# Local attention: queries and keys of all tiles projected first, values behind them in two parts, and the loop's edges in another order

### Which function is being tuned?

```python
for l in range(2):
    h = shift_token(x)                       # half of the channels from the token before
    q, k, v = split(h @ wqkv[l], 3)          # 128 -> 3 x 512, 8 heads of 64
    q = l2norm(q) * q_scale[l]
    k = l2norm(k) * k_scale[l]
    q, k = rotary_xpos(q, k)
    # windows of 64 tokens; a query sees its own window and the one before
    sim = where(mask, -max, 8.0 * q @ k.T)
    o = softmax(sim) @ v
    x = x + o @ wo[l]
    h = layer_norm(shift_token(x)) * ln_g[l] + ln_b[l]
    a, g = split(h @ w1[l] + b1[l], 2)
    x = x + (a * gelu(g)) @ w2[l] + b2[l]
```

### What does the change do?

Per tile TensorE now projects 1,024 columns into two banks, three tiles in turn. The values of tiles 0 to 3 are projected behind all of that and evicted behind the last square; those of tiles 4 to 7 inside unit 0 of the loop, where filler matmuls stood, which go to unit 2. In VectorE's program two rotation steps move from before unit 0 to behind its maximum, and the first reciprocal stands ahead of unit 1's maximum. At the end, the output projections of tiles 4 and 5 go to either side of unit 16's transposes, tile 6 ahead of the feed-forward transposes, tile 7 behind them; and a layer-norm square goes ahead of the last unit's exponentials.

```diff
 GpSimd, mixed_values
                 pool.wait_ge(sem["qkT_D"], PIECES * (T // 2 * l + t // 2 + 1))
+                pool.wait_ge(sem["v_ev"], T * l + t + 1)
 ScalarE
+                def values_d(b):
+                    for t in range(TB * b, TB * b + TB):
+                        act.wait_ge(sem["v_mm"], T * l + t + 1)
+                        nc.scalar.activation(qkvD[:, t, 2 * INNER:3 * INNER], ps[:, (t + 4) % 6, :], ACT.Copy)\
+                            .then_inc(sem["v_ev"], 1)
                 for t in range(T):
                     act.wait_ge(sem["d_mm"], T * l + t + 1)
-                    k = 3 * (t % 2)
-                    nc.scalar.activation(qkvD[:, t, :], ps[:, k:k + 3, :].rearrange("p a b -> p (a b)"), ACT.Copy)\
+                    k = 2 * (t % 3)
+                    nc.scalar.activation(qkvD[:, t, 0:2 * INNER], ps[:, k:k + 2, :].rearrange("p a b -> p (a b)"), ACT.Copy)\
                         .then_inc(sem["d_ev"], 1)
...
                         if t == T - 1:
+                            values_d(0)
                             for k, (p, i) in enumerate(FIRST_PIECES):
                                 turned_qk(p, i, 1 - k % 2)
...
                 for u in range(UNITS + 2):
+                    if u == UNITS - 1:
+                        squares_d(0)
                     if u < UNITS:
...
+                    if u == 0:
+                        values_d(1)
                     if u + 5 < UNITS:
                         turned_qk((u + 5) // PIECES, (u + 5) % PIECES, u % 2)
-                    if u == UNITS - 1:
-                        squares_d(0)
 VectorE
                 rest = later_rotations()
-                next(rest)
-                next(rest)
+                def rates(U):
+                    dve.wait_ge(sem["expD"], 4 * (U + 1))
+                    c = 4 * (U % 4)
+                    if U >= 4:
+                        dve.wait_ge(sem["normD"], U - 3)
+                    free(V.reciprocal(sm("rsD", 16)[:, c:c + 4], sm("sumD", 16)[:, c:c + 4]), "ratesD")
                 for u in range(UNITS + 1):
                     U = UNITS * l + u
+                    if u == 1:
+                        rates(U - 1)
                     if u < UNITS:
...
                     next(rest, None)
                     if u == 0:
+                        next(rest)
+                        next(rest)
                         factors(1)
-                    if u >= 1:
-                        dve.wait_ge(sem["expD"], 4 * U)
-                        c = 4 * ((U - 1) % 4)
-                        if U >= 5:
-                            dve.wait_ge(sem["normD"], U - 4)
-                        free(V.reciprocal(sm("rsD", 16)[:, c:c + 4], sm("sumD", 16)[:, c:c + 4]), "ratesD")
+                    if u >= 2:
+                        rates(U - 1)
                     next(rest, None)
 TensorE
-                    if t == 1 and l:
+                    if t == 2 and l:
                         pe.wait_ge(sem["g_ev"], B * l)
-                    if t >= 2:
-                        pe.wait_ge(sem["d_ev"], T * l + t - 1)
-                    for i in range(3):
-                        ins = M(ps[:, 3 * (t % 2) + i, :], tile_T(t), w_d1[:, l, 512 * i:512 * i + 512], start=True, stop=True)
+                    if t >= 3:
+                        pe.wait_ge(sem["d_ev"], T * l + t - 2)
+                    for i in range(2):
+                        ins = M(ps[:, 2 * (t % 3) + i, :], tile_T(t), w_d1[:, l, 512 * i:512 * i + 512], start=True, stop=True)
                     ins.then_inc(sem["d_mm"], 1)
+                def values_d(t):
+                    if t < 6:
+                        pe.wait_ge(sem["d_ev"], T * l + 6 + t // 2)
+                    else:
+                        pe.wait_ge(sem["v_ev"], T * l + t - 5)
+                    M(ps[:, (t + 4) % 6, :], tile_T(t), w_d1[:, l, 1024:1536], start=True, stop=True).then_inc(sem["v_mm"], 1)
+                for t in range(TB):
+                    values_d(t)
...
                     if k == 1:
-                        pe.wait_ge(sem["d_ev"], T * l + T - 1)
+                        pe.wait_ge(sem["v_ev"], T * l + TB)
...
                         s_d(u)
                         if u == 0:
+                            for t in range(TB, T):
+                                values_d(t)
+                        if u == 1:
+                            pe.wait_ge(sem["v_ev"], T * (l + 1))
+                        if u == 2:
                             keep_busy(8)
+                    if u == UNITS:
+                        pe.wait_ge(sem["expD"], 4 * (U - 1))
+                        project_o(TB, late_o(TB))
                     if 2 <= u < UNITS + 2:
                         ... transposes of unit u - 2
+                    if u == UNITS:
+                        project_o(TB + 1, late_o(TB + 1))
                     if u >= 3:
                         ... pv_d(t, u - 3)
-                    if u > UNITS:
-                        if u == UNITS + 1:
-                            pe.wait_ge(sem["expD"], 4 * (U - 2))
-                        else:
-                            turn_e(0)
-                        for t in range(2 * u - 2 * UNITS + 2, 2 * u - 2 * UNITS + 4):
-                            project_o(t, ps[:, 0, P * (t - TB):P * (t - TB) + P])
+                project_o(TB + 2, late_o(TB + 2))
+                turn_e(0)
+                project_o(TB + 3, late_o(TB + 3))
```

More of the change, by code:

```diff
@@ L287, in projected_o, with late_o @@
             return ps[:, (6, 7, 0, 6)[t], 256:256 + P]
+        def late_o(t):
+            return ps[:, 0, P * (t - TB):P * (t - TB) + P]
         def shifted_d(b):
```

### What did one profiled run look like?

One profiled execution on the slowest core, in us unless ns is written; L12 is line 12 of the kernel. 1 busy time (PEld: TensorE's weight loads), 2 busy tenths in 40 slices (PEclk: granted clock), 3 DMA queues, 4 the chain that ended last, 5 costly groups with the idle time before them and its releaser, 6 DMA issues.

```text
span 774.1 us, 13306 instructions
## 1 busy us (share of the span) xinstructions
PE 626.8 (81%) x4818; PEld 378.4 (49%) x4818; DVE 544.9 (70%) x1123; ACT 501.2 (65%) x1189; POOL 236.1 (31%) x237
## 2 busy tenths in 40 slices
PE   7579987686688988985898978778688889677986
PEld 3322223264255655662655545454467655355754
DVE  7784326737899988958877777649984556977554
ACT  5459997654577877842567657739468547758752
POOL 5030006003388977983200000000154300035410
PEclk9769997899755555577579999989679899969989
DMA  9400000000000000000000000000000000000000
GB/s 283 158 1 1 1 1 1 0 1 0 1 2 1 1 1 1 1 2 0 1 1 2 1 1 2 2 0 1 0 2 2 2 1 0 1 1 2 3 1 27
DMA packets 9204, 9.88 MB, mean 13 GB/s; under 512 B 2890, under 2 KB 7988, under 8 KB 9012
## 3 DMA queue, kind: packets, MB, share of 16 engines
q1 hardware_dynamic: 9140, 9.04, 3.6%
HBM read 8.51 MB, written 0.52 MB: 12 GB/s over the span
## 4 chain that ended last, share of the span: by engine, by line
PE 44%; DVE 34%; ACT 11%; issue 8%; POOL 1%; DMA 1%; ACTq 0%; DVEq 0%; POOLq 0%
PE ps L1452 5%; PE ps L1712 4%; DVE s_nmB L1095 4%; PE ps L1615 4%; PE ps L1695 3%; ACT arena L578 3%; PE ps L1732 3%; PE ps L1523 2%; PE ps L1806 2%; PE ps L1602 2%; PE ps L1495 2%; PE ps L1917 2%; DVE s_nmD L1366 2%; PE ps L1854 2%; PE ps L1440 2%
## 5 line engine op out<-in xcount | busy, mean ns | idle before, releaser
L422 POOL TENSOR_SCALAR arena<-arena,s_rB,s_zpu 128x512 uint8<-128x512 f32 x128 | 116.0, 944 | 34.7 <-DVE s_rB L1068 33.9
L616 ACT ACTIVATE arena<-ps,s_nmB 128x512 f32<-128x512 f32 x128 | 86.6, 683 | 31.4 <-DVE s_nmB L1095 30.8
L638 ACT ACTIVATE arena<-ps,s_nmx 128x512 f32<-128x512 f32 (+3 forms) x128 | 60.7, 527 | 50.1 <-DVE s_nmx L1193 49.7
L1095 DVE TENSOR_REDUCE s_nmB<-ps 128x2 f32<-128x1024 f32 x64 | 77.3, 1217 | 6.6 <-PE ps L1602 6.2
L456 POOL COPY arena<-arena 64x512 f32<-64x512 f32 x16 | 12.4, 773 | 217.5 <-PE ps L1799 215.6
L1188 DVE TENSOR_REDUCE s_nmx<-ps 128x1 f32<-128x512 f32 (+3 forms) x128 | 56.6, 483 | 21.4 <-PE ps L1698 20.9
L578 ACT ACTIVATE arena<-ps 128x1024 f32<-128x1024 f32 x64 | 60.9, 1026 | 6.9 <-PE ps L1507 6.8
L1458 PE MATMUL ps<-ones 128*128 128x512 f16 x150 | 44.2, 446 | 24.0 <-ACT s_rn L569 3.6
L1615 PE MATMUL ps<-cst,arena 128*128 128x128 f32 x256 | 61.0, 417 | 1.7 <-POOL arena L422 0.8
L1615 PEld LDWEIGHTS ps<-cst,arena 128*128 128x128 f32 x256 | 48.8, 218 | 14.7 <-POOL arena L422 8.2
L1602 PE MATMUL ps<-staged 8*128 8x512 f16 x128 | 45.8, 580 | 12.4 <-ACT arena L616 11.5
(11 more groups left out here) (337 smaller groups left out, 1508.0 us busy)
## 6 DMA issues: line engine op xcount, KB each, us to landing
w_d<-in_wqkv SPq DMA_DIRECT2D x2, 768.0 KB
vec<-in_vec SPq DMA_DIRECT2D x1, 1200.0 KB, 10.5
vec<-in_vec SPq DMA_DIRECT2D x1, 960.0 KB, 8.1
w_h<-in_w SPq DMA_DIRECT2D x2, 341.0 KB
x_tok<-in_x SPq DMA_DIRECT2D x1, 512.0 KB, 3.9
arena<-in_w_f SPq DMA_DIRECT2D x2, 256.0 KB, 7.8
rope<-in_rope SPq DMA_DIRECT2D x1, 512.0 KB, 8.9
w_do<-in_wo SPq DMA_DIRECT2D x2, 256.0 KB
```

Source lines behind the costliest of these rows:

```text
L422: nc.gpsimd.tensor_scalar(u8[:, n % 4, j // 2, :, 2 * (j % 2)], prob[:, n % 2, j * 512:j * 512 + 512], sm("rB", 8)[:, c:c + 1], sm("zpu", ...
L616: nc.scalar.activation(prob[:, n % 2, j * 512:j * 512 + 512], ps[:, j, :], ACT.Exp, bias=sm("nmB", 8)[:, c:c + 1], accum_out=sm("sumB", 8) ...
L638: nc.scalar.activation(probC[:, n % 2, at(qt):at(qt) + w], ps[:, bank, col:col + w], ACT.Exp, bias=nmx[:, TB * b + qt, h:h + 1]).then_inc( ...
L1095: free(V.tensor_reduce(sm("nmB", 8)[:, c:c + 2], ps[:, 2 * half:2 * half + 2, :], X, ALU.max, negate=True), "maxB")
```

### How fast was the old version?

| what | value |
|---|---|
| time, median of 3 runs | 777.06 us (776.28 to 779.78) |
| profiled execution, its own time | 775.85 us |
| span of the profile | 774.1 us |
| TensorE matmul busy | 626.8 us (81%) |
| VectorE busy | 544.9 us (70%) |
| ScalarE busy | 501.2 us (65%) |
| GpSimd busy | 236.1 us (31%) |
| chain that ended last: TensorE, VectorE, ScalarE, issue | 44%, 34%, 11%, 8% |
| mean granted TensorE clock, share of full | 0.817 |

### What happened to the run time?

New time over old: 0.9843, so faster.

The changed kernel takes 763.43 us (median of 4 runs, 762.39 to 764.35) against 776.67 us for the kernel before in the same comparison: a ratio of 0.9843, 95% interval 0.9821 to 0.9864, so 13.2 us less by the medians (10.6 to 13.9 us by the interval).

What follows compares the result with a forecast made beforehand. ScalarE was taken to pace each layer's front, with VectorE running gapless behind it and carrying the early loop. 2 x (2.5 front + 1.3 loop's end) = 7.6 us off 777.06 gave 769.5 us, range 764.5 to 774.5.

Steps and rivals of the forecast that it cites:

- the end of the loop: Loop's end: two output projections go into TensorE's idle time and a square ahead of the exponentials; 1.3 us per layer.
- The 2.94 us for two projections: Loop's end: of four output projections TensorE does in the open, the first two take 2.94 us.
- The front: Each layer's opening: narrower evictions on ScalarE bring the fourth square and VectorE's run earlier; 2.5 us per layer carried.
- its terms, 1.7 and 0.8 us: Front: four evictions 0.42 us shorter each give 1.7 us; TensorE hands over the first tile about 0.8 us sooner.
- 2.3 for the second maximum: Front: the second row maximum moves by only about 2.3 us, since the rotation must end before TensorE turns the queries.
- Order in VectorE's program: Two rotation steps (1.22 and 1.4 us) leave the first maximum's way; the second maximum gains nothing from that.
- the first maximum come 4.9 us sooner: Start of the loop: earlier front plus two rotation steps out of the way bring the first row maximum about 4.9 us sooner.
- the reciprocal that stands ahead of the second maximum: Early loop: it lets GpSimd start sooner, but nothing is counted, since VectorE carries the early loop.
- The counter-case: Loop's first transposes: late values and fillers hold TensorE's queue some 3 us per layer; about 781 us, slower given 0.05.

Runs made afterwards that it cites:

- old front: Changed kernel with all 1,536 columns of a tile projected and evicted together again, loop edges and end as changed; 774.11 us, ratio 0.9947.
- old end: Changed kernel with the four projections behind the last units again and the square behind the exponentials; 772.55 us, ratio 0.9931.

### Why was the prediction wrong: right places, sizes too small?

**Main cause.** The kernel gained 13.2 us (776.67 to 763.43 us) from two places of similar size. The split of the values shortens ScalarE's part of the front, so VectorE starts its unbroken run sooner: the second row maximum of a layer came at 40.08 and 42.40 us before and at 37.49 and 39.47 us after, and went back to 40.00 and 42.33 us when the old front alone was put back. And the end of the loop, from the last row maximum to the first gelu, fell from 14.9 to 11.9 us per layer. More than half of that came because TensorE no longer drops to half clock there: with the old order of the projections and ten idle-filling matmuls in their place it fell to 12.98 us.

**The step that failed most: the end of the loop.** The forecast counted 1.3 us per layer for two output projections moved into TensorE's idle time and a square moved ahead. It measured 3.0 us. What the forecast priced was about right: against the same kernel with idle time filled by useless matmuls, the moved projections and the square were worth 1.1 us. What it put at nothing was the clock. The 2.94 us for two projections were taken for work of a fixed length, and they ran partly at the low clock: in a stretch of 4.0 us ahead TensorE had been busy 1.90 us, and in the 7.5 us behind the granted clock was 0.65. With the idle time used, by projections or by fillers, it was 1.00, and a pair took 2.05 us. Every matmul of that stretch got shorter, not only those that moved. Fillers alone took the end from 14.22 and 14.95 us (the changed kernel with its old end) to 12.98 us in both layers, 1.6 us per layer. The Trainium skill, page "TensorE: Matmul & The Clock Gate", section "HAM oscillation — how this bites in real kernels", says of a kernel whose TensorE waits for transfers between bursts that it is throttled again in the wait and starts the next burst slow. Here TensorE waited for GpSimd and ScalarE, at most 1.32 us at a time; the clocks of 0.65 and 1.00 agree with that page in direction, for another kind of wait.

In the kernel before, the chain of waits ran through TensorE from the values products to the feed-forward part, with all four projections in it (start, us, what):

```profile
611.75 1.12 PE ps L1854 x16
612.87 1.05 PE ps L1888 x4
613.92 1.05 PE ps L1854 x16
614.97 2.88 PE ps L1806 x16
617.85 0.61 PE ps L1854 x16
618.46 0.59 PE ps L1440 x4
619.05 1.79 PE ps L1806 x16
```

The chain of the changed kernel shows what ends last there now:

```profile
604.82 1.51 ACT dev L719 x7
606.33 0.97 ACT arena L731 x2
607.32 0.66 ACT L483
...
609.64 1.15 DVE o_tok L1355 x4
610.82 0.70 DVE o_tok L781
611.54 0.70 DVE arena L299
612.29 1.16 PE ps L1836 x8
```

ScalarE's load of the square-root table (line 483) and VectorE's layer norm carry the end, and of four projections one is left in the chain.

**The front: right mechanism, the layer's gain a third too small.** The forecast was 2.5 us per layer (its terms, 1.7 and 0.8 us, make 2.5; it writes 2.3 for the second maximum and then carries 2.5). The reasoning held where it was exact: the fourth tile's square ends 2.7 us earlier in the first layer (12.62 us after the layer's first copy in place of 15.34 us), VectorE's second rotation starts 2.5 us earlier (13.99 in place of 16.51 us), and the second maximum follows by 2.6 and 2.9 us. Left out was what comes behind: from unit 1 to unit 15 the loop took 52.9 us in both layers before and 51.9 us in both after. Of the 3.6 and 4.0 us that a layer gained up to its last maximum, about 1 us lies there. From the maximum of unit 2 to that of unit 4 the clock was 0.50 to 0.55 in both layers before; after, it was 1.00 in the first layer and 0.74 and 0.86 in the second. How much of that 1 us is lasting stays open: two kernels with the same front and loop, which differ only at the loop's end, took 51.86 to 53.11 us for the stretch.

**Order in VectorE's program: rightly counted as nothing for the second maximum.** The forecast had the first maximum come 4.9 us sooner, 2.6 us of it because two rotation steps leave its way, and the second maximum gain nothing from these. The first maximum came 5.2 us sooner in both layers. With the two steps put back, it came 2.7 us later and the second within 0.4 us of where it had been. The forecast took no gain for the reciprocal that stands ahead of the second maximum. With it put back, the loop from unit 1 to unit 15 took 52.51 and 51.60 us, inside the scatter, and at full clock the maximum of unit 4 came 11.59 us behind that of unit 1, against 11.56 us in the changed kernel.

**The counter-case did not happen.** It had the late values and the fillers behind them hold TensorE's queue ahead of the first transposes, for 781 us. TensorE was through with them at 556.0 us of the first layer, against 559.24 us for the same transposes before. Without those fillers the loop was not shorter (51.97 and 53.28 us).

**A loss that was not foreseen.** Behind the first gelu the changed kernel needs 1.9 us more (43.3 against 41.4 us in both layers together). In the second layer 24 projections of the feed-forward part took 4.23 us where they had taken 2.94 us, at a clock of 0.72 from 740 to 746 us against 1.00 for 754 to 760 us before. The work ahead of them was the same in both kernels: 5.16 and 5.17 us busy of 6 at a clock of 1.00, then 1.79 us of idle time. So the same idle time was followed by a low clock in one kernel and not in the other. All five kernels with the new end lose there (42.9 to 44.7 us). In the changed kernel it is the second layer that pays; with the reciprocal or the rotation steps put back it is the first layer that pays (17.90 in place of 16.62 us, the clock again at 0.72), and without the fillers in the loop both layers do (18.17 and 26.52 us). The two kernels with the old end, with and without fillers, do not lose (41.6 and 41.7 us). Why the clock falls there was not tried.

**Taken together.** The forecast was 2 x (2.5 + 1.3) = 7.6 us. The traces show 5.5 us up to the second maxima, 2.1 us in the loops, 6.0 us at the ends, 1.9 us lost behind and 0.7 us from ahead of the layers, which no part of the change touches: 12.4 us, of which 11.7 us lie inside the layers. 777.06 less 11.7 is 765.4 us, which the range just holds; that the measured time fell 1.1 us below the range is less than the untouched part varies by (513.0 to 519.3 us), but the sum was too small by about a third either way. By whole times the halves gave less: 5.1 us for the kernel with the old end (772.55 against 777.65 us) and 4.5 us for the one with the old front (774.11 against 778.61 us), together 9.6 us of the 13.2. In the traces of these two the untouched part ahead of the layers was 5.4 and 4.0 us longer than in the changed kernel's. Inside the layers the halves do add up: putting the old end back cost 4.4 us and putting the old front back 7.1 us, 11.5 of the 11.7 us, in one trace each, with the scatter of the loops in them.

### What carries over to other kernels?

Before pricing work that moves into TensorE's idle time, read the granted clock of the stretch behind that idle time: if it is low, filling the gap can shorten everything that follows, as it did here in both layers, and the rows of before are no measure of what is left. Taking the part that the next engine doesn't need out of an eviction pays as often as the eviction stands in the chain (here four tiles), and the part put off must find an idle place. Where the untouched part of a kernel varies by several microseconds, judge a change by stretches between fixed points inside the trace, and by several traces.

### What did the runs show of the hardware that was not expected?

The same program ahead of the layers took from 513.0 to 519.3 us over the traces of eight kernels, without any edit in it. The stretch from unit 1 to unit 15 took 51.8 to 53.1 us in six passes of one and the same code (both layers of the changed kernel and of the two that differ from it only at the loop's end). The granted clock of its early units ran from 0.50 to 1.00 within one of them: with the old end alone put back, 1.00 up to the maximum of unit 2 of the first layer and 0.50 between those of units 3 and 4. The Trainium skill, page "TensorE: Matmul & The Clock Gate", section "Part 1: The HAM clock gate (the "warmup" mystery)", says of a kernel's start that the number of slow matmuls of one and the same kernel differs from run to run. The six passes agree with that, in the middle of a kernel.

Transposes ran at both levels like other matmuls: a group of four at the end of the loop took 1.12 us at a granted clock of 0.50 before, and 0.66 us at 1.00 after.
